# Reordering loads, stores, a context rotation and a value product in the first four slots of an attention and expert layer

**Profiler page.** How to read it: one execution, slowest core, us unless ns; L and a number is a source line. 1 busy time by engine, 2 the same in 40 slices (tenths; PEclk the granted TensorE clock), 3 DMA queues, 4 the chain that set the end, 5 groups by cost and what they waited for, 6 DMA issues and landing times.

```text
span 3286.9 us, 47021 instructions
## 1 busy us (share of the span) xinstructions
PE 3255.6 (99%) x17050; PEld 2364.1 (72%) x17050; DVE 2488.6 (76%) x4460; ACT 1266.4 (39%) x3590; POOL 1846.5 (56%) x1548
## 2 busy tenths in 40 slices
PE   6999999999999999999999999999999999999999
PEld 4777777777777777777777777777777777774444
DVE  5777878787877878787878778787878787764443
ACT  3443433434343434334343434343343434342322
POOL 5765646474655556464746555564647465435444
PEclk8999999999999999999999999999999999999999
DMA  6556554545445454545454454545454544537664
GB/s 230 206 195 211 163 197 139 184 155 188 157 159 186 150 180 148 198 139 184 155 190 156 158 187 149 181 148 197 141 184 154 190 157 129 174 146 294 231 224 160
DMA packets 182407, 581.47 MB, mean 177 GB/s; under 512 B 18849, under 2 KB 33313, under 8 KB 161441
## 3 DMA queue, kind: packets, MB, share of 16 engines
q1 hardware_dynamic: 179872, 575.30, 51.1%
q0 software_dynamic: 2304, 3.15, 0.7%
HBM read 516.19 MB, written 68.48 MB: 178 GB/s over the span
## 4 chain that ended last, share of the span: by engine, by line
PE 96%; POOL 1%; DVE 1%; DMA 1%; issue 0%; ACT 0%; SPq 0%; POOLq 0%
PE ps_q L1361 11%; PE ps_q L1268 8%; PE ps_q L1269 8%; PE ps_q L1270 8%; PE ps_out L1268 7%; PE ps_out L1270 7%; PE ps_out L1269 7%; PE ps_big L1268 5%; PE ps_big L1269 5%; PE ps_big L1270 5%; PE ps_big L1506 5%; PE ps_s L1378 4%; PE ps_s L1385 3%; PE ps_s L1268 2%; PE ps_s L1520 2%; PE ps_s L1270 2%
## 5 line engine op out<-in xcount | busy, mean ns | idle before, releaser
L653 POOL TENSOR_TENSOR rot<-rot,turned 128x512 f32<-128x512 f32 x768 | 980.8, 1291 | 1131.3 <-DVE turned L1164 966.9
L1128 DVE TENSOR_TENSOR acc<-ps_out,acc 128x512 f32<-128x512 f32 x507 | 350.5, 691 | 154.8 <-PE ps_out L1270 142.0
L832 ACT ACTIVATE probs<-ps_s,neg_max 128x128 f32<-128x128 f32 x1024 | 361.5, 371 | 175.0 <-DVE neg_max L1132 175.0
L827 ACT ACTIVATE q_hi<-ps_q 128x512 fp32r<-128x512 f32 x253 | 151.6, 599 | 714.6 <-PE ps_q L1270 714.6
L1268 PE MATMUL ps_out<-v_ring,ctx_hi 128*128 128x512 f32 x1014 | 408.1, 402 | 0.4 <-DVE acc L1128 0.4
L1270 PE MATMUL ps_out<-v_ring,ctx_lo 128*128 128x512 f32 x1014 | 396.3, 391 | 0.0
L1268 PE MATMUL ps_q<-xt_hi,wq_ring 128*128 128x512 f32 x1012 | 395.0, 390 | 0.9 <-ACT xt_hi L747 0.9
L1269 PE MATMUL ps_out<-v_ring,ctx_hi 128*128 128x512 f32 x1014 | 395.8, 390 | 0.0
L1269 PE MATMUL ps_q<-xt_lo,wq_ring 128*128 128x512 f32 x1012 | 393.9, 389 | 0.0
L1270 PE MATMUL ps_q<-xt_hi,wq_ring 128*128 128x512 f32 x1012 | 393.8, 389 | 0.0
L1361 PE MATMUL ps_q<-rot,qr_w 128*64 128x512 f32 x1536 | 360.0, 604 | 11.2 <-issue 10.3
(11 more groups left out here) (175 smaller groups left out, 6614.3 us busy)
## 6 DMA issues: line engine op xcount, KB each, us to landing
wq_ring<-wq_split SPq DMA_DIRECT2D x240, 512.0 KB, 3.3
v_ring<-v_split SPq DMA_DIRECT2D x120, 1024.0 KB, 4.8
kcq_ring<-kcq_split SPq DMA_DIRECT2D x240, 384.0 KB, 3.0
wide<-weight_rows SPq DMA_DIRECT2D x16, 2048.0 KB, 9.0
acc<-x_dram SPq DMA_DIRECT2D x32, 512.0 KB, 4.0
attended<-acc SPq DMA_DIRECT2D x32, 512.0 KB, 5.1
y<-attended SPq DMA_DIRECT2D x16, 1024.0 KB, 6.2
kept<-attended SPq DMA_DIRECT2D x16, 1024.0 KB, 11.3
```

Source lines behind the costliest of these rows:

```text
L653: nc.gpsimd.tensor_tensor(rot[:, at, j], rot[:, at, j], turned[:, j], ALU.add).then_inc(rot_sum, 1)
L832: last = nc.scalar.activation(probs[:, side, b], ps_s[side][:, b * P:(b + 1) * P], ACT.Exp, bias=neg_max[:, side, b:b + 1], accum_out=row_ ...
L1128: nc.vector.tensor_tensor(acc[:, b], out_bank(t.n, b)[:], acc[:, b], ALU.add).then_inc(acc_added, 1)
```

**Starting point.**

| what | before |
|---|---|
| time, median of three | 3287.03 us (3285.74 to 3287.69) |
| profiled execution | 3288.68 us, span 3286.9 us |
| busy PE, PEld, DVE, ACT, POOL | 99%, 72%, 76%, 39%, 56% of the span |
| chain that ended last | PE 96%, POOL 1%, DVE 1%, DMA 1% |
| PE busy, 0 to 40, 40 to 80, 80 to 120, 120 to 160 us | 26.94, 29.18, 38.56, 39.86 us of 40 each |
| granted clock in these | 0.99, 0.80, 1.00, 1.00 |
| L1268 ps_big<-q_hi,kcq_ring, mean of one in the whole run | 393 ns |

**Task.**

```python
q_hk = (hidden_q @ Wq.T).reshape(Bv, Sv, H, K)            # hidden_q is layernorm(x)
q_big = jnp.einsum('bshk,hkq->bshq', q_hk, w_kc_q)
q_big = _apply_rope(q_big, sin_q[None, :, None, :], cos_q[None, :, None, :])
kv_r = _apply_rope(kv_c, sin_k[None], cos_k[None])
q_r = jnp.einsum('bshq,hqr->bhsr', q_big, W_qr)
k_r = jnp.einsum('bld,hdr->bhlr', kv_r, W_kr)
scores = jnp.einsum('bhsr,bhlr->bhsl', q_r, k_r)
attn = jax.nn.softmax(scores, axis=-1)
ctx_c = jnp.einsum('bhsl,bld->bhsd', attn, kv_r)
ctx_lat = jnp.einsum('bhsd,hkd->bhsk', ctx_c, w_kc_kv)
return ctx_lat.transpose(0, 2, 1, 3).reshape(Bv, Sv, H * K) @ Wo.T
```

**Change tried.** In the list of the SP queue the first loads of x rows, the group's context, most of qr_w, acc and the next group's context and turned x move to other places of slots 0 to 3, and in slots 0 to 2 the first store of split wq goes behind the loads beside it. GpSimd rotates group 0's context in slot 1 and not ahead of slot 0, and in slot 0 makes one split earlier. In slot 0 the second value product goes between the second and the third tile of the second expansion, with its ScalarE copy moved up, and VectorE's kvt_lo goes to the end of the slot. The first query takes its passes in another order, those with xt_lo last, and waits for xt_lo only there.

```diff
@@ -495,7 +495,7 @@
                     store_weights(t.routes(0, 3))
                 if t.drains():
                     return
-                if t.p in (0, 2) and t.has_next_group() and t.n > 0:
+                if t.p in (0, 2) and t.has_next_group() and t.n > 2:
                     load_x_rows(t.g + 1, t.p // 2)
                 if t.p == 4 and t.has_next_group():
                     load_kvt(t.g + 1)
@@ -503,23 +503,33 @@
                 load_wq(t, 1)
                 if t.n == 0:
                     sp.dma_start(qr_w[:, 0:2], qr[:, 0:2]).then_inc(qr_loaded, 16)
+                    load_x_rows(1, 0)
                 if t.p == 5 and t.has_next_group():
                     load_scales(t.g + 1)
                 if t.splits(0):
                     store_kcq(t.p, 1)
-                if t.splits(-1):
+                if t.splits(-1) and t.n > 2:
                     store_wq(t.pair(-1), 0)
                 if ends_group:
                     store_acc(t, 0)
                 load_kcq(t, 0)
+                if t.n == 0:
+                    sp.dma_start(first_kv[:, 0], kv_groups[0]).then_inc(kv_loaded, 16)
+                if t.n == 1:
+                    sp.dma_start(qr_w[:, 2:H], qr[:, 2:H]).then_inc(qr_rest_loaded, 16)
+                if t.n == 2:
+                    for half in range(2):
+                        load_acc(0, half)
+                    load_x_rows(1, 1)
+                if t.splits(-1) and t.n <= 2:
+                    store_wq(t.pair(-1), 0)
                 if t.splits(-1):
                     store_wq(t.pair(-1), 1)
                     store_kcq(t.pair(-1), 0)
                 if ends_group and t.has_group():
                     refill_acc(t, 0)
-                if t.p == 1 and t.has_next_group():
+                if t.p == 1 and t.has_next_group() and t.g > 0:
                     load_turned(t.g + 1)
-                if t.p == 1 and t.has_next_group():
                     load_kv(t.g + 1)
                 load_v(t)
                 if t.splits(2):
@@ -530,12 +540,11 @@
                         refill_acc(t, 1)
                 load_kcq(t, 1)
                 if t.n == 0:
-                    load_x_rows(1, 0)
                     load_v_raw(1)
-                if t.n == 1:
-                    sp.dma_start(qr_w[:, 2:H], qr[:, 2:H]).then_inc(qr_rest_loaded, 16)
-                    for half in range(2):
-                        load_acc(0, half)
+                if t.n == 2:
+                    load_kv(1)
+                if t.n == 3:
+                    load_turned(1)
                 if t.splits(2) and t.splits(1) and t.n >= 3:
                     load_v_raw(t.pair(1))
                 if t.p == 4 and t.has_next_group():
@@ -553,7 +562,6 @@
             load_kvt(0)
             sp.dma_start(kr_raw[:], kr).then_inc(kr_loaded, 16)
             sp.dma_start(tab_kv[:], rope_kv).then_inc(consts_loaded, 16)
-            sp.dma_start(first_kv[:, 0], kv_groups[0]).then_inc(kv_loaded, 16)
             for side in range(2):
                 store_wq(0, side)
             store_kcq(0, 0)
@@ -682,6 +690,9 @@
                     add_turned_halves(t.n - 1, 1, 2)
                 if t.splits(0) and t.n > 0:
                     split_lo(t.p, 3)
+                if t.n == 1:
+                    pool.wait_ge(consts_loaded, 32)
+                    rotate_context(0)
                 if t.runs(2):
                     scale_probs(t, 0)
                     scale_probs(t, 1)
@@ -689,13 +700,16 @@
                     split_lo(t.pair(-1), 0)
                 if t.runs(0):
                     add_turned_whole(t.n, 0, t.p % 2)
+                if t.n == 0:
+                    split_lo(t.pair(-1), 1)
                 if t.p == 7 and t.has_next_group():
                     rest_of_x(t.g + 1, 2)
                     rest_of_x(t.g + 1, 3)
                 if t.runs(0):
                     add_turned_halves(t.n, 0, t.p % 2)
+                if t.splits(-1) and t.n > 0:
+                    split_lo(t.pair(-1), 1)
                 if t.splits(-1):
-                    split_lo(t.pair(-1), 1)
                     split_lo(t.pair(-1), 2)
                 if t.p == 3 and t.has_next_group():
                     deviations(t.g + 1)
@@ -722,8 +736,6 @@
             rotate_turned(0)
             pool.wait_ge(kr_hi_done, 1)
             nc.gpsimd.tensor_tensor(kr_lo[:], kr_raw[:], kr_hi[:].bitcast(fp32), ALU.subtract).then_inc(kr_lo_done, 1)
-            pool.wait_ge(consts_loaded, 32)
-            rotate_context(0)
             over_slots(pool, slot)
 
         @block.scalar
@@ -911,9 +923,11 @@
                     v_hi(t, 1)
                 if not t.queries_first():
                     take_q_r(t)
+                if n == 0:
+                    v_hi(t, 1)
                 if t.splits(-1):
                     split_hi(t.pair(-1), 2)
-                if n in (0, 1):
+                if n == 1:
                     v_hi(t, 1)
                 last_part(t)
                 if t.runs(2):
@@ -1118,6 +1132,11 @@
                 nc.vector.tensor_tensor(ctx_lo[:, rows].rearrange("p b h s -> p (b h s)"), ps_s[half][:],
                                         ctx_hi[:, rows].rearrange("p b h s -> p (b h s)").bitcast(fp32),
                                         ALU.subtract).then_inc(ctx_lo_done, 1)
+
+            def rest_of_kvt(t):
+                dve.wait_ge(kvt_hi_done, t.g + 1)
+                nc.vector.tensor_tensor(kvt_lo[:], kvt[:, 0].rearrange("p b l -> p (b l)"), kvt_hi[:].bitcast(fp32),
+                                        ALU.subtract).then_inc(kvt_lo_done, 1)
 
             def add_out(t, b):
                 if not t.runs(3):
@@ -1216,10 +1235,8 @@
                     v_lo(t, 0)
                 beside_last_out(t)
                 add_out(t, 3)
-                if p == 0 and t.has_group():
-                    dve.wait_ge(kvt_hi_done, t.g + 1)
-                    nc.vector.tensor_tensor(kvt_lo[:], kvt[:, 0].rearrange("p b l -> p (b l)"), kvt_hi[:].bitcast(fp32),
-                                            ALU.subtract).then_inc(kvt_lo_done, 1)
+                if p == 0 and t.has_group() and n > 0:
+                    rest_of_kvt(t)
                 if p == 2 and t.has_group():
                     dve.wait_ge(kv_hi_done, t.g + 1)
                     nc.vector.tensor_tensor(kv_lo[:], kv_next[:], kv_hi[:].bitcast(fp32), ALU.subtract).then_inc(kv_lo_done, 1)
@@ -1295,9 +1314,7 @@
                     return
                 if t.p == 0 and side == 0:
                     pe.wait_ge(xt_hi_done, GB * (t.g + 1))
-                    if t.g == 0:
-                        pe.wait_ge(xt_lo_done, GB)
-                    else:
+                    if t.g > 0:
                         pe.wait_ge(x_rest_done, KT * t.g)
                 if t.splits(0):
                     pe.wait_ge(w_lo_done, 4 * t.p + side + 1)
@@ -1310,6 +1327,18 @@
                 else:
                     at_least(pe, q_lo_done, 2 * t.n)
                 tile = [slice(k * K, (k + 1) * K) for k in range(KT)]
+                if t.written_out and t.n == 0 and side == 0:
+                    out = query_bank(t, side)[:]
+                    for k in range(KT):
+                        columns = xt_hi[:, 0, k].rearrange("p b s -> p (b s)")
+                        nc.tensor.matmul(out, wq_ring[:, side, 0, tile[k]], columns, start=k == 0, stop=False)
+                        nc.tensor.matmul(out, wq_ring[:, side, 1, tile[k]], columns, start=False, stop=False)
+                    pe.wait_ge(xt_lo_done, GB)
+                    for k in range(KT):
+                        last = nc.tensor.matmul(out, wq_ring[:, side, 0, tile[k]], xt_lo[:, 0, k].rearrange("p b s -> p (b s)"),
+                                                start=False, stop=k == KT - 1)
+                    last.then_inc(q_done, 1)
+                    return
                 last = three_passes(query_bank(t, side)[:], [((wq_ring[:, side, 0, tile[k]], wq_ring[:, side, 1, tile[k]]),
                                                (xt_hi[:, t.g % 2, k].rearrange("p b s -> p (b s)"),
                                                 xt_lo[:, t.g % 2, k].rearrange("p b s -> p (b s)"))) for k in range(KT)])
@@ -1324,7 +1353,8 @@
                 else:
                     pe.wait_ge(kcq_loaded[side], 16 * (t.n + 1))
                 for j in range(QT):
-
+                    if t.written_out and t.n == 0 and side == 1 and j == 2:
+                        v_product(t, 1)
                     at_least(pe, rope_done, QT * (2 * t.n + side - 1) + max(j + 1, 2))
                     cols = slice(j * P, (j + 1) * P)
                     last = three_passes(ps_big[j][:], [((kcq_ring[:, side, 0, cols], kcq_ring[:, side, 1, cols]),
```

**Predicted.** TensorE, busy 99% of the span, was taken to bound the kernel, with only holes in its first four slots to win. 4.5 + 2.5 + 2 + 6 = 15 us, less 1: 3287 - 14 = 3273 us, range 3264 to 3280.

**Outcome.** The kernel needs nearly the same time, 0.4% less.

The changed kernel takes 3272.39 us (median of six runs, 3270.85 to 3275.45) beside 3286.02 us of the kernel before: 13.6 us less, a ratio of 0.996 with a 95% interval of 0.9948 to 0.9972. The profiled execution took 3275.45 us, the slowest of the six, with a span of 3273.7 us, 13.2 us under that of before.

What follows compares the result with a forecast made beforehand.

Steps and rivals of the forecast that it cites:

- the direction: Whole kernel: faster by over 0.2% at chance 0.88, within 0.2% at 0.08, slower at 0.04.
- the main cause: Slots 1 and 2: TensorE's holes of 4.5 and 9.5 us come from waits for x_rows and wq_ring_raw transfers.
- Slot 0: Value product in the 2.0 us hole before the third rotated tile, kvt_lo later, earlier first query: 2 us saved.
- Slot 1: Earlier x_rows load removes the whole 4.5 us wait for q_lo; 2.5 us more back from the clock.
- Slot 2: Of the 9.5 us hole some 6 us go; 3 to 4 us remain, as the rotation's 4.3 us delays splits.
- Slot 3: Tighter transfers in slot 3 give back 1 us.
- the forecast's way to the other side: Rotation delays splits in slots 1 and 2, clock falls, turned x opens a slot 3 hole: about 3290 us; slower 0.04.

**Why the prediction came out as it did.**

The time, forecast at 3273 us, came out at 3272.39, and the direction and the main cause were as forecast. But that the sum came within a microsecond was luck: some of its terms were wrong, in opposite directions.

The main cause: TensorE stood still in slots 1 and 2 for transfers that came late in the queue, and the reordered loads closed both holes. In slot 1 it waited 4.51 us for q_lo, which VectorE makes behind the statistics of the x rows; their load went out at 33.92 us before and goes out at 21.19 us after. In slot 2 it waited 9.53 us for a copy that ScalarE makes behind the split of wq, whose load stood behind some 4 MB. With the loads that had stood ahead of slot 2's wq put back alone, the kernel took 3281.19 us, 8.8 us more than the changed one, and the hole was there again at 11.6 us. With the x rows alone put back it took 3276.52 us, 4.1 us more, and TensorE waited 3.7 us for q_lo.

Point by point. Each slot is measured by how much the lead over the kernel before grows in it; the lead is how much earlier than before ScalarE's first copy of a slot starts.

- Slot 0: forecast 2 us from the value product between the rotated tiles, the later kvt_lo and an earlier first query. The profile shows 2.7 us, and the hole of 1.99 us is gone. Right in size; which of slot 0's edits brought it was not tried apart, and an earlier first query is not shown.
- Slot 1: forecast 4.5 us of hole and 2.5 of clock, 7 in all. The hole went, but a wait for wo_raw, which the forecast did not name, came in. Measured 5.6 us in one profile, where that wait was 1.64 us and the clock stayed full, and 2.7 in a second, where it was 2.06 us and the lower clock came back (4.75 us for the reduced queries against 2.80). The term was too large. The low clock was also read off the wrong row: the first matmul behind the hole took 0.79 us, but so does one at full clock behind a value product. The sign is the next one, 0.63 us and not 0.40, as rows of the kernel before show, the first behind the hole and the others at full clock:

```profile
40.22 0.63 PE L1269 MATMUL ps_big<-q_lo,kcq_ring 128*128 128x512 f32 x1
...
52.49 0.80 PE L1268 MATMUL ps_q<-xt_hi,wq_ring 128*128 128x512 f32 x1
53.12 0.40 PE L1269 MATMUL ps_q<-xt_lo,wq_ring 128*128 128x512 f32 x1
```

- Slot 2: forecast that only some 6 us would go and that 3 to 4 us of hole would remain with its clock loss, since the context rotation, moved to slot 1, would delay the splits. Measured 10.2 us (10.9 in the second profile): 1.50 us of hole remained (0.73), and the reduced queries ran at full clock, 2.80 us. This step failed, and it is the rotation that was judged wrongly. Its 4.0 us in slot 1 (36.94 to 40.97 us) fit in time that GpSimd otherwise spends waiting: with the rotation put back ahead of slot 0, GpSimd waits in slot 1 for 3.14 us ahead of the split of wq and 2.60 ahead of the split of kcq. Ahead of slot 0 it is what costs: with the rotation and its load put back there the kernel took 3279.37 us, 7.0 us more, with TensorE waiting 3.9 us for wo_raw in slot 1.
- Slot 3: forecast 1 us given back to tighter transfers. The loss came one slot later, in slot 4, and was 5.5 us in one profile and 3.8 in the second (1.14 and 1.19 us of waits in the first, and then the lower clock). This term was mis-sized, and the forecast's way to the other side named its cause: the megabyte of turned x, the next group's x. With this load issued in slot 4, behind the slot's wq, TensorE lost 0.1 us there and the kernel took 3269.5 us. By the medians that is 2.9 us, and the slowest of its four runs (3270.25 us) is just under the fastest of the changed kernel's six (3270.85); the 95% intervals of the two ratios overlap, so the gain in time is less certain than the cause.

The parts are not to be added up. The rotation was worth 7.0 us with the loads moved and nothing without them: moved alone on the kernel before it gave 3286.85 against 3287.2 us, since ScalarE got slot 2's wq at 69.01 us in place of 69.47, whenever TensorE got there. What was won ahead of a wait on a transfer was kept only where that transfer came earlier too.

The Trainium skill, in DMA: Bandwidth & Descriptors, section "Two DMAs through the same engine are not ordered", says that within one queue of one DMA engine descriptors start in order, though they are pipelined. The trace agrees as far as it reaches: small loads issued behind megabytes were used late (256 KB of wq, issued from 95.12 us, at 102.70), and with that megabyte of turned x issued behind them ScalarE's wait was 1.09 us and not 3.79.

**What to carry to other kernels.**

Where engines run their lists in order, look for the transfer that a busy engine's list stands on, then for what is queued ahead of it, and move the loads that nobody needs yet behind it; a load moved out of one hole has to be placed against the next slots' loads too, or it can open a hole there. Work on a side engine that comes before splits and stores is paid for by the loads queued behind those stores, once these set the pace: 7.0 us here with the loads moved, nothing before. Judge such edits together and follow a mark through the slots: one of them alone can show nothing, because the next wait takes back what it won.

**What the runs showed of the hardware.**

The granted clock can fall behind short waits, and the same waits need not lower it. In the changed kernel TensorE waited 1.14 and 1.19 us in slot 4; the granted clock was 0.93 from 104 to 108 us and 0.50, which is 1.2 GHz, from 108 to 114. The windows of that stretch (stretch, its length, busy us of PE, PEld, DVE, ACT and POOL, then the granted clock, the share of the DMA engines and GB/s):

```profile
104.00:108.00 4.00, 1.67 (x12) 1.06 (x10) 3.24 (x7) 3.30 (x10) 2.98 (x3) 0.93 0.00 0
108.00:112.00 4.00, 4.00 (x8) 1.23 (x10) 3.92 (x7) 0.60 (x1) 1.95 (x3) 0.50 0.54 184
```

Of the 5.5 us lost there, 2.3 were waits and the rest went at the lower clock, 2.1 of it in the reduced queries (4.91 against 2.79 us one slot earlier). A second profile of the same kernel had the same two waits and a mean clock of 0.96, not 0.91, from 80 to 120 us, and lost 3.8. With the x rows alone put back the waits were 1.07 and 1.19 us, the clock was 1.00 from 108 to 116 us, and 2.3 us were lost, the waits alone. In slot 1 it was the same with one wait for wo_raw: behind 2.06 us in the second profile the clock was 0.50 from 38 to 42 us, behind 2.03 us in the kernel with turned x issued in slot 4 it was 1.00 from 36 to 40. So the length of the waits alone did not decide it; what did, these runs do not show. The Trainium skill, in TensorE: Matmul & The Clock Gate, section "What's actually happening", calls the throttled state the default that activity releases; the trace agrees, since at 114.80 us, after 6.8 us of matmuls without a pause, the rows are back at full speed.

The start of the run moves by itself: ScalarE's first copy into q_hi began at 17.61 and at 16.41 us in two profiles of the same kernel, and between 15.4 and 17.6 in all eight. A difference of 2 us between two profiles' spans says nothing about a change for that reason; the lead from slot to slot says more, and where the clock fell in one of them it too differs, by 2.9 us in slot 1 between those two.
